# Four steps in one VectorE operation for head sums and weighings of graph attention

**Profile.** The page is one execution under the profiler, slowest core; times in us unless marked ns, Lnnn a source line. Parts: engine busy times, 40 slices in busy tenths (PEclk is TensorE's granted clock), DMA queues, the critical chain, the costliest instruction groups (busy, mean ns, idle before and its releaser), DMA issues. The chain is left out here.

```text
span 4722.2 us, 78954 instructions
## 1 busy us (share of the span) xinstructions
PE 3961.8 (84%) x20965; PEld 3042.9 (64%) x20966; DVE 3106.3 (66%) x8510; ACT 1942.2 (41%) x5450; POOL 2185.0 (46%) x2307
## 2 busy tenths in 40 slices
PE   7787878787778996499989977777777777999999
PEld 4555555555555995499944445656565557888888
DVE  5599999999997543011122238887887875666665
ACT  2455555455552331133323356655556532222222
POOL 5477777767771332300022247777777751111111
PEclk9899999999998997799999978787887888999999
DMA  5576666666663114311134455555555531000000
GB/s 196 185 203 183 185 185 185 186 185 186 182 185 112 40 39 157 109 36 37 34 142 181 175 196 162 165 167 156 167 162 162 166 96 54 16 18 16 18 16 12
DMA packets 239462, 597.33 MB, mean 126 GB/s; under 512 B 46938, under 2 KB 130238, under 8 KB 223711
## 3 DMA queue, kind: packets, MB, share of 16 engines
q0 software_dynamic: 112976, 348.83, 26.5%
q1 hardware_dynamic: 126222, 245.45, 14.6%
HBM read 478.12 MB, written 115.99 MB: 126 GB/s over the span
## 5 line engine op out<-in xcount | busy, mean ns | idle before, releaser
L271 POOL DMA_INDIRECT attn_KV<-kv_tab,attn_stage x832 | 880.4, 1058 | 369.8 <-issue 192.8
L1810 POOL DMA_INDIRECT rel_V<-h_tab,rel_stage x832 | 836.8, 1006 | 294.4 <-issue 227.8
L384 PE MATMUL attn_SP<-attn_KV 128*128 128x264 f32 x1664 | 556.6, 423 | 226.4 <-DVE node L485 216.3
L1913 PE MATMUL rel_SP<-rel_V,rel_OH 128*128 128x264 f32 x1664 | 570.4, 481 | 2.7 <-DVE node L1980 1.4
L384 PEld LDWEIGHTS attn_SP<-attn_KV 128*128 128x128 f32 x1664 | 266.8, 190 | 465.1 <-DVE node L485 311.3
L372 PE MATMUL attn_QP<-node,attn_OHT 128*128 x1664 | 446.1, 393 | 30.0 <-ACT attn_OHT L288 25.8
L2189 ACT ACTIVATE moe_HT<-moe_HB,moe_b 128x128 f32<-128x128 f32 x800 | 228.1, 368 | 565.6 <-PE moe_HB L2205 565.6
L2205 PE MATMUL moe_HB<-moe_YT,moe_W 128*128 128x128 f32 x3200 | 401.9, 280 | 0.0
L485 DVE SCALAR_TENSOR_TENSOR node<-node,same,attn_SP 128x264 f32 x832 | 393.2, 473 | 9.8 <-PE attn_SP L384 2.5
L1913 PEld LDWEIGHTS rel_SP<-rel_V,rel_OH 128*128 128x128 f32 x1664 | 352.6, 233 | 71.2 <-ACT rel_OH L1848 12.3
L2205 PEld LDWEIGHTS moe_HB<-moe_YT,moe_W 128*128 128x128 f32 x3200 | 380.0, 193 | 19.2 <-issue 16.6
(11 more groups left out here) (332 smaller groups left out, 6892.7 us busy)
## 6 DMA issues: line engine op xcount, KB each, us to landing
rel_OHT<-dst_rows SPq DMA_DIRECT2D x52, 1024.0 KB
h_tab<-pr_H SPq DMA_DIRECT2D x50, 1056.0 KB, 4.0
attn_KV<-kv_tab,attn_stage POOLq DMA_INDIRECT x832, 4.2
rel_V<-h_tab,rel_stage POOLq DMA_INDIRECT x832
kv_tab<-qkv_KV SPq DMA_DIRECT2D x50, 256.0 KB, 2.6
attn_runs<-runs SPq DMA_DIRECT2D x52, 192.0 KB
rel_runs<-runs SPq DMA_DIRECT2D x52, 192.0 KB
Wd<-in_wd SPq DMA_DIRECT2D x8, 1024.0 KB, 16.9
```

What stands on the lines that cost most here:

```text
L271: pool.indirect_dma_start(out=KV[:, i * IT + u, 0:2 * FEAT], out_offset=None, in_=d["kv_tab"][:, :], in_offset=bass.IndirectOffsetOnAxis(a ...
L384: pe.matmul(SP[u % SUMS][:, 0:NUMC], KV[:, j * IT + u, 0:P], KV[:, j * IT + u, FEAT:ROW], start=True, stop=True).then_inc(s["sums"], 1)
L1810: pool.indirect_dma_start(out=V[:, i * IT + u, :], out_offset=None, in_=d["h_tab"][:, :], in_offset=bass.IndirectOffsetOnAxis(ap=stage[:, ...
L1913: pe.matmul(SP[(c * IT + u) % SUMS][:, 0:NUMC], OH[:, j * IT + u, :], V[:, j * IT + u, :], start=True, stop=True).then_inc(s["sums"], 1)
```

**Old kernel.**

| what | us |
|---|---|
| median of 3 runs | 4725.18 (4719.63 to 4726.07) |
| profiled execution | 4724.08, span 4722.2 |
| VectorE busy in 800 to 1100 us | 298.63 of 300 |
| TensorE matmul busy in the same stretch | 239.85 |
| GpSimd busy there | 210.46 |
| ScalarE busy there | 154.61 |
| `sum_heads`, whole program | 280.4 in 416 operations of 674 ns |
| `product`, whole program | 280.4 in 416 operations of 674 ns |
| attention `add`, whole program | 393.2 in 832 operations of 473 ns |

**Computes.**

```python
q = (nfeat @ Wq.T).reshape(n, HEADS, HEAD_DIM) / SCALING
k = (nfeat @ Wk.T).reshape(n, HEADS, HEAD_DIM)
v = (nfeat @ Wv.T).reshape(n, HEADS, HEAD_DIM)
attn = jnp.einsum('ehd,ehd->eh', k[src], q[dst])
attn = attn + attn_bias
m = jax.ops.segment_max(attn, dst, num_segments=n)
a = jnp.exp(attn - m[dst])
s = jax.ops.segment_sum(a, dst, num_segments=n)
a = a / s[dst]
out = jax.ops.segment_sum(v[src] * a[:, :, None], dst, num_segments=n)
```

**Modification.** Head sums and weighings take four steps in one operation instead of two, `sum_heads` at odd v and `weigh` at v = 1, 3 and twice at 7. The semaphores that count them count by fours. ScalarE makes one minus the rescale factor and one minus the product that comes back from TensorE, where VectorE subtracted one and added one.

```diff
 # ScalarE
-                        act.wait_ge(s["reduced"], k * PAIRS + (2 * q + 2))
+                        act.wait_ge(s["reduced"], k * QUADS + (q + 1))
...
                         act.activation(fac[0:1, 2, :], fac[0:1, 1, :], ACT.Exp, scale=-1.0).then_inc(s["fac_out"], 1)
+                        act.wait_ge(s["fac_out"], g + 1)
+                        act.activation(fac[0:1, 3, :], fac[0:1, 2, :], ACT.Relu, scale=-1.0, bias=1.0).then_inc(s["fac_less"], 1)
...
-                        act.copy(FAC[:, :], pfac).then_inc(s["rescaled"], 1)
+                        act.activation(FAC[:, :], pfac, ACT.Relu, scale=-1.0, bias=1.0).then_inc(s["rescaled"], 1)
 # TensorE
-                        pe.wait_ge(s["weighted"], c * PAIRS + (v + 1))
+                        pe.wait_ge(s["weighted"], c * QUADS + (v // 2 + 1))
...
-                        pe.wait_ge(s["reduced"], (g + 1) * PAIRS)
+                        pe.wait_ge(s["reduced"], (g + 1) * QUADS)
 # VectorE
-                def sum_heads(k, i, v):
+                def sum_heads(k, i, q):
                     if has(k, G):
-                        dve.wait_ge(s["product"], k * PAIRS + (v + 1))
-                        if v == 0:
+                        dve.wait_ge(s["product"], k * PAIRS + (2 * q + 2))
+                        if q == 0:
                             need(dve, s["st_turned"], k)
-                        dve.tensor_reduce(ST[:, :].rearrange("p (h s) -> p s h", s=IT)[:, 2 * v:2 * v + 2, :],
-                                          KV[:, i * IT + 2 * v:i * IT + 2 * v + 2, 0:FEAT].rearrange("p s (a b) -> p s a b", b=DH),
+                        at = i * IT + 4 * q
+                        dve.tensor_reduce(ST[:, :].rearrange("p (h s) -> p s h", s=IT)[:, 4 * q:4 * q + 4, :],
+                                          KV[:, at:at + 4, 0:FEAT].rearrange("p s (a b) -> p s a b", b=DH),
                                           AX.X, ALU.add).then_inc(s["reduced"], 1)
-                def weigh(c, j, v):
-                    if has(c, G) and v < PAIRS:
-                        at = j * IT + 2 * v
+                def weigh(c, j, q):
+                    if has(c, G):
+                        at = j * IT + 4 * q
...
-                        dve.scalar_tensor_tensor(acc, FAC[:, :].unsqueeze(2).to_broadcast([P, HEADS, DH]), 1.0, acc, ALU.add, ALU.mult
-                                                 ).then_inc(s["rescale"], 1)
+                        dve.tensor_tensor(acc, acc, FAC[:, :].unsqueeze(2).to_broadcast([P, HEADS, DH]), ALU.mult).then_inc(s["rescale"], 1)
...
-                        dve.scalar_tensor_tensor(den, FAC[:, :], 1.0, den, ALU.add, ALU.mult).then_inc(s["rescale"], 1)
+                        dve.tensor_tensor(den, den, FAC[:, :], ALU.mult).then_inc(s["rescale"], 1)
...
-                        dve.tensor_scalar(fac[0:1, 3, :], fac[0:1, 2, :], -1.0, None, ALU.add).then_inc(s["fac_less"], 1)
 # VectorE, in the loop over v
-                        if v == 6:
-                            factor(g)
                         add(c, blks, 2 * v)
                         if v == 1:
                             scan_back(g, j)
-                        if v < PAIRS - LEAD:
-                            weigh(c, n, v + LEAD)
+                        if v == 1 or v == 3:
+                            weigh(c, n, 2 + v // 2)
                         if v == 7 and has(g, G):
                             dve.wait_ge(s["w_copied"], g + 1)
                             weigh(g, j, 0)
-                        sum_heads(k, i, v)
+                        if v % 2 == 1:
+                            sum_heads(k, i, v // 2)
                         add(c, blks, 2 * v + 1)
                         if v == 7:
                             weigh(g, j, 1)
-                            weigh(g, j, 2)
```

More of the change, by code:

```diff
@@ L192, in attention_layer @@
     BANKS = 3
-    LEAD = 3
     SUMS = 2
@@ L447, in product @@
                                           ALU.mult).then_inc(s["product"], 1)
-                def sum_heads(k, i, v):
+                def sum_heads(k, i, q):
                     if has(k, G):
-                        dve.wait_ge(s["product"], k * PAIRS + (v + 1))
-                        if v == 0:
+                        dve.wait_ge(s["product"], k * PAIRS + (2 * q + 2))
+                        if q == 0:
                             need(dve, s["st_turned"], k)
-                        dve.tensor_reduce(ST[:, :].rearrange("p (h s) -> p s h", s=IT)[:, 2 * v:2 * v + 2, :],
-                                          KV[:, i * IT + 2 * v:i * IT + 2 * v + 2, 0:FEAT].rearrange("p s (a b) -> p s a b", b=DH),
+                        at = i * IT + 4 * q
+                        dve.tensor_reduce(ST[:, :].rearrange("p (h s) -> p s h", s=IT)[:, 4 * q:4 * q + 4, :],
+                                          KV[:, at:at + 4, 0:FEAT].rearrange("p s (a b) -> p s a b", b=DH),
                                           AX.X, ALU.add).then_inc(s["reduced"], 1)
-                def weigh(c, j, v):
-                    if has(c, G) and v < PAIRS:
-                        at = j * IT + 2 * v
-                        rows = KV[:, at:at + 2, FEAT:2 * FEAT].rearrange("p s (a b) -> p s a b", b=DH)
-                        dve.tensor_tensor(rows, rows, KV[:, at:at + 2, 2 * FEAT:ROW].unsqueeze(3).to_broadcast([P, 2, HEADS, DH]),
+                def weigh(c, j, q):
+                    if has(c, G):
+                        at = j * IT + 4 * q
+                        rows = KV[:, at:at + 4, FEAT:2 * FEAT].rearrange("p s (a b) -> p s a b", b=DH)
+                        dve.tensor_tensor(rows, rows, KV[:, at:at + 4, 2 * FEAT:ROW].unsqueeze(3).to_broadcast([P, 4, HEADS, DH]),
                                           ALU.mult).then_inc(s["weighted"], 1)
@@ L531, in maxima @@
                                                  row_l[:, IT - 1::IT], ALU.add, ALU.max).then_inc(s["rows_f"], 1)
-                def factor(g):
-                    if has(g, G):
-                        dve.wait_ge(s["fac_out"], g + 1)
-                        dve.tensor_scalar(fac[0:1, 3, :], fac[0:1, 2, :], -1.0, None, ALU.add).then_inc(s["fac_less"], 1)
                 dve.memset(m.node[:, 0:NUMC], 0.0)
```

**Outcome.** Slower: a run takes 1.3% more time than it did.

The changed kernel takes 4787.98 us (median of 6 runs, 4781.41 to 4789.84), the kernel before 4724.39 us beside it: a ratio of 1.0134, 95% interval 1.0121 to 1.0147. It is 63.6 us slower. The loss lies in the attention stage. There `add_bias` starts once in each of the 52 iterations, and from its first start to its last there were 1233.1 us before (214.1 to 1447.2) and 1297.9 us after (211.2 to 1509.1), 64.8 us more.

A forecast was written before the change was run, and what follows sets the result against it. VectorE's own instruction stream was taken to bound the attention stage. 31 us saved and 38 us added made the kernel 7 us slower, 4732 us, range 4704 to 4754 us.

The forecast's parts named there:

- only VectorE's own stream counts: Attention stage: VectorE, busy 298.6 of every 300 us, sets the pace and the other engines wait for it.
- The saving: Attention stage: eight joins save 0.52 us an iteration, the tiny operation moved to ScalarE 0.07 us; 31 us in all.
- The price of a join: Joining two VectorE operations in the attention stage saves about 0.065 us, not the 0.14 us that durations suggest.
- The add behind the add: Attention stage, v = 0, 2, 4, 6: two adds directly in a row cost 0.18 us extra each time, 38 us in all.
- the dearer case: Attention adds priced like the relational stage's pair, the second starting 0.21 us after the first ends: 58 us added.
- TensorE in time: Attention stage: TensorE's sums should be ready in time for all adds; no cost was counted for it.

**Why the prediction was wrong.**

**The main cause.** The kernel became slower because the change put four pairs of dependent adds directly behind each other in every iteration of an engine that was almost never idle. With the adds pulled apart, at full TensorE clock, the attention stage (from its first to its last iteration) took 60.0 us less (1208.7 against 1268.7 us); by the medians of the whole kernel it was 52 us. A second cost of 29.2 us, by the medians 28.8 us, came from TensorE's clock: with small transposes put into its pauses, and nothing else changed, the stage fell from 1297.9 to 1268.7 us. With both costs away the stage took 1208.7 us against 1233.1 us before, so the change itself saved 24.4 us, by the medians 17.2 us. 60.0 and 29.2 less 24.4 is 64.8 us, the growth of the stage; this sum comes out by its making, as each figure is a difference between neighbours in one row of kernels. In another order the shares differ: with the adds pulled apart and no transposes the stage was 82.4 us shorter than in the changed kernel (1215.5 against 1297.9 us), and the transposes then gave 6.8 us more. So most of the clock's cost appears only together with the adds behind adds.

**What bounds the kernel.** The prediction said that in the attention stage only VectorE's own stream counts. For the kernel before that held (298.6 of 300 us busy, 4.0 us of waiting before the adds). For the changed kernel it did not: its adds waited 34.1 us for TensorE.

**The saving.** It was priced at 31 us, from distances between starts and not from durations: 27 us for eight joins an iteration, at 0.065 us each, and 4 us for the small operation that moved to ScalarE. The price of a join held. With every joined operation cut in two again, at a TensorE clock of 0.99 to 1.00, the stage grew by 31.6 us, 0.077 us a join, and 4.0 us of that were more waiting for TensorE, which leaves 0.068 us. Durations would have said 0.14 us each, twice as much. The whole of the change without its costs saved less than the 31 us: 24.4 us, by the medians 17.2 us. Some of the rest is 7.7 us of waiting for TensorE against 2.5 us before; the remainder is not explained. The part that moved to ScalarE was never run alone.

**The add behind the add.** The mechanism was foreseen: four times an iteration an add must wait until the one before is complete. Its price was the first step that failed. It was taken from the add behind the small rescaling, which starts 0.11 us after its end, and gave 0.18 us a time and 38 us in all. An add behind an add starts 0.21 us after the end of the first in the changed kernel, 0.29 us over the 0.40 us that an add takes with an independent operation behind it, and 52 to 60 us in all. The pair of adds in the relational stage had shown that very 0.21 us and was named as the dearer case, at 58 us; it was the nearest row, an add behind itself, and should have carried the sum. The kernel before also has such pairs in the last iterations of its own attention stage, as at 1455.27 and 1455.95 us, with the same 0.21 us.

The traces show what goes with the size of the gap. Between two such adds VectorE's queue has an operation of 21 ns that waits for the semaphore of the add before, and a register operation of 57 ns, and the gap is 0.21 us, in the relational stage too. Behind the small rescaling of the attention stage stands the semaphore operation alone, and the gap is 0.10 to 0.11 us. With neither between, the gap is 0.04 us: the relational stage's first add starts at 3297.68 us, behind a rescaling of 0.16 us from 3297.48 us on, and two dependent sums of 0.48 us in the last stage take 1.00 us together. So the size of the operations does not make the difference, as both 0.48 us and 0.16 us ones have the 0.04 us. No run took these operations of the queue away from the attention adds, so what that would save is not shown.

The Trainium skill's page "VectorE: DVE Perf Modes", section "The DRAIN you can't avoid", says that for eight copies in a row a semaphore after each costs nothing extra against one after the last. That is measured on copies. For the adds of this kernel the measurement decides, and here waiting for the one directly before did cost time: the start-to-start distance was 0.69 us, and 0.40 us where an independent operation stood behind.

**TensorE in time.** The prediction had TensorE's sums ready in time for all adds, without a row for it, and so put this wait at nothing. That was the second step that failed. In the new order two operations of 1.13 us stand side by side between two adds, and TensorE pauses for 2.25 us where its longest wait for an add had been 1.1 us. The length of one operation is not the reason: with each of them cut in two in its place TensorE still paused for 2.3 us, and with the long operations kept and the adds pulled apart the granted clock rose from 0.97 to 0.99 and the adds' wait for TensorE fell from 34.1 to 12.8 us. In about every second iteration of the changed kernel TensorE's granted clock then was 0.50, four matmuls took 2.02 instead of 1.11 us, and an add of VectorE waited up to 1.3 us for its sum, 34.1 us in all. Other pauses of that length, as one of 2.20 us, were followed by the full clock; what decides between them stays open. Neither the prediction's range (up to 4754 us) nor its dearest case (58 us for the adds less 31 us) reached 4788 us.

The Trainium skill's page "TensorE: Matmul & The Clock Gate", Part 1, says that the array's clock is throttled by default and that activity releases it, at 1.2 or 2.4 GHz. The trace agrees: a clock of 0.50 after the pause, and 1.00 on average from 270 to 1400 us once the pauses were filled.

**Long operations as such.** That operations over 1024 elements are themselves the loss is ruled out: with the order kept and the operations cut in two again, the kernel was slower still (4838.88 us against 4787.98 us), and with the long operations kept and the adds apart it was faster than before (4713.60 us).

**What to carry to other kernels.**

On a saturated engine, count what stands between an operation and the one that needs its result: joining small independent operations can take out the filler that hid a dependency, and here that cost about twice what the joins saved. Joins gain the distance between starts, not the duration, so keep the joined work between dependent ones (here: a product between two adds) and take the price of a new adjacency from a row with the same operation behind itself and the same semaphore and register operations between the two in the queue: by these the gap was 0.04, 0.11 or 0.21 us. More work between two operations that another engine waits for also means longer pauses there; look whether TensorE keeps its granted clock through them.

**What the runs showed of the hardware that was not expected.**

An attention add that waits for the add right ahead of it started 0.21 us after its end, an add behind the small rescaling 0.10 to 0.11 us, and a dependent operation with no semaphore or register operation between the two in the queue 0.04 us. And more work for TensorE made the kernel faster: 42 transposes an iteration that nobody reads, 2184 in all, took the changed kernel from 63.6 to 34.8 us over the kernel before, with TensorE's granted clock at 1.00 instead of 0.97 on average.
